# Layer norms from per-block statistics instructions in a four-layer graph network

**Trace summary.** The page is one execution under the profiler, slowest core; times in us unless marked ns, Lnnn a source line. Parts: engine busy times, 40 slices in busy tenths (PEclk is TensorE's granted clock), DMA queues, the critical chain, the costliest instruction groups (busy, mean ns, idle before and its releaser), DMA issues. The chain is left out here.

```text
span 6473.6 us, 79162 instructions
## 1 busy us (share of the span) xinstructions
PE 4486.8 (69%) x27812; PEld 3206.8 (50%) x27812; DVE 5090.3 (79%) x12501; ACT 2199.2 (34%) x3353; POOL 327.7 (5%) x170
## 2 busy tenths in 40 slices
PE   6996688888766435452678978575368888847982
PEld 2443377767656335442567867464222222216982
DVE  5887488888518888888888989895649999994875
ACT  2332567666411111111234444233041222214542
POOL 0000000000020000000001000000002022020000
PEclk9997799999889678777889999787689999978996
DMA  8552000000033112111212222112023333314850
GB/s 199 202 200 92 1 2 2 2 2 1 1 115 123 57 53 108 71 72 55 84 72 88 93 80 83 64 64 34 17 70 101 114 111 107 113 35 164 289 189 16
DMA packets 177849, 541.61 MB, mean 84 GB/s; under 512 B 20204, under 2 KB 62303, under 8 KB 177303
## 3 DMA queue, kind: packets, MB, share of 16 engines
q1 hardware_dynamic: 172246, 531.90, 23.7%
q0 software_dynamic: 5120, 3.97, 0.3%
HBM read 524.17 MB, written 11.56 MB: 83 GB/s over the span
## 5 line engine op out<-in xcount | busy, mean ns | idle before, releaser
L680 PE MATMUL ps<-ident,arena 125*125 125x125 f32 x3200 | 539.3, 302 | 863.9 <-DVEq L1186 863.9
L712 PE MATMUL ps<-arena 125*125 125x129 f32 x6400 | 834.5, 289 | 315.3 <-DMA arena<-in_adj_tiles 306.2
L1488 DVE SCALAR_TENSOR_TENSOR arena<-arena,pair 125x1000 f32<-125x1000 f32 x800 | 939.3, 1250 | 69.9 <-ACT arena L1451 69.9
L712 PEld LDWEIGHTS ps<-arena 125*125 125x125 f32 x6400 | 782.3, 199 | 387.1 <-DMA arena<-in_adj_tiles 302.5
L688 PE MATMUL ps<-arena,turned 125*125 125x129 f32 x6400 | 912.3, 290 | 8.0 <-ACT turned L794 8.0
L680 PEld LDWEIGHTS ps<-ident,arena 125*125 125x125 f32 x3200 | 469.5, 215 | 903.8 <-DVEq L1186 903.7
L1506 PE MATMUL ps<-arena 125*64 125x500 f32 x3200 | 763.4, 600 | 194.4 <-DVE arena L1488 194.4
L794 ACT ACTIVATE turned<-ps 125x500 f32<-125x500 f32 x800 | 465.3, 585 | 1268.9 <-PE ps L680 1268.5
L688 PEld LDWEIGHTS ps<-arena,turned 125*125 125x125 f32 x6400 | 838.7, 202 | 19.8 <-ACT turned L794 13.3
L1506 PEld LDWEIGHTS ps<-arena 125*64 125x64 f32 x3200 | 197.4, 137 | 757.4 <-DVE arena L1488 527.3
L1139 DVE SCALAR_TENSOR_TENSOR arena<-arena,wt 125x5000 f32<-125x5000 f32 x80 | 434.1, 5426 | 155.6 <-issue 155.6
(11 more groups left out here) (349 smaller groups left out, 6048.9 us busy)
## 6 DMA issues: line engine op xcount, KB each, us to landing
arena<-in_adj_wide SPq DMA_DIRECT2D x400, 500.0 KB, 4.5
arena<-in_adj_tiles SPq DMA_DIRECT2D x400, 488.3 KB
arena<-in_adj_wide SPq DMA_DIRECT2D x100, 1000.0 KB, 4.7
x_saved<-arena SPq DMA_DIRECT2D x2, 2240.0 KB
arena<-x_saved SPq DMA_DIRECT2D x2, 2240.0 KB
arena<-att_saved SPq DMA_DIRECT2D x1, 2257.5 KB
arena<-in_x SPq DMA_DIRECT2D x1, 2240.0 KB
arena<-in_h SPq DMA_DIRECT2D x1, 2240.0 KB
```

Of the source, the lines that this page charges most:

```text
L680: mm = pe.transpose(banks_turn[:, g % 2, c * P:(c + 1) * P], work[b % depth][:, j:j + P], ident[0:P, 0:P])
L712: mm = pe.matmul(acc_spread, ring[:, j * P:(j + 1) * P], values[:, j, :], start=(j == 0), stop=False)
L1488: v.scalar_tensor_tensor(out=weight(m).rearrange("p (g w) -> p g w", g=2), in0=rows(ERB + h * N + r * PASS, PASS).rearrange("p (g w) -> p ...
```

**Starting point.**

| what | value |
|---|---|
| median of 3 runs | 6468.54 us (6465.03 to 6469.6) |
| profiled execution | 6475.32 us, span 6473.6 us |
| PE busy | 4486.8 us (69%) |
| DVE busy | 5090.3 us (79%), 12501 instructions |
| ACT busy | 2199.2 us (34%) |
| mean granted TensorE clock | 0.867 |

**Computes.**

```python
N, F = 5000, 128
def _layernorm(x, axis=-1, eps=1e-05):
    m = jnp.mean(x, axis=axis, keepdims=True)
    v = jnp.var(x, axis=axis, keepdims=True)
    return (x - m) / jnp.sqrt(v + eps)

x = _layernorm(x + _L0_gnn_ref(x, adj, ...))    # label-masked, row-normalised adj @ x, mixed with h0
x = _layernorm(x + _L1_gnn_ref(x, adj, ...))    # 2 steps of R @ Xf and of top-p attention, then:
#     h = X + Z;  return (h - mu) / sqrt(var(h) + 1e-5) * ln_g + ln_b
x = _layernorm(x + _L2_gnn_ref(x, adj, ...))    # 4-head masked attention, silu, expmap
x = _layernorm(x + _L3_gnn_ref(x, adj, ...))    # masked attention and a GRU cell
```

**Modification.**

`layer_norm` takes the statistics of each block of 128 features with one `bn_stats` instruction per block, which writes six numbers for a partition (count, mean and sum of squared deviations of the even and of the odd elements), kept in 240 columns of `cols`. Mean and variance are put together from these with small operations on 40 columns. Subtracting the mean and scaling by the inverse deviation become one `tensor_scalar` per block, whose two scalars are columns. For the inner norm of the second layer the statistics instructions stand in `mix_in`, behind each group's addition. The scratch table for the squares is no longer used.

```diff
+        def halves_of(v, y, lo=0, hi=NB):
+            for b in range(lo, hi):
+                v.bn_stats(norm_parts[:, b, :], y[:, b, :])
+
+        def layer_norm(v, y, stat, s_var, s_std, n, known=False):
             mean, var = stat[:, 0:NB], stat[:, NB:2 * NB]
-            v.tensor_reduce(mean, y, AX.X, ALU.add)
+            if not known:
+                halves_of(v, y)
             v.drain()
-            v.tensor_scalar(mean, mean, 1.0 / F, None, ALU.mult)
+            part = lambda k: norm_parts[:, :, k:k + 1]
+            even, odd = part(1), part(4)
+            v.tensor_tensor(mean.unsqueeze(2), even, odd, ALU.add)
+            v.tensor_tensor(var.unsqueeze(2), part(2), part(5), ALU.add)
+            v.tensor_tensor(odd, odd, even, ALU.subtract)
             v.drain()
-            v.tensor_tensor(y, y, per_row(mean), ALU.subtract)
+            v.tensor_scalar(mean, mean, 0.5, None, ALU.mult)
+            v.tensor_tensor(even, odd, odd, ALU.mult)
+            v.tensor_scalar(var, var, 1.0 / F, LN_EPS, ALU.mult, ALU.add)
             v.drain()
-            v.tensor_tensor(sq, y, y, ALU.mult)
-            v.drain()
-            v.tensor_reduce(var, sq, AX.X, ALU.add)
-            v.drain()
-            v.tensor_scalar(var, var, 1.0 / F, LN_EPS, ALU.mult, ALU.add)
+            v.scalar_tensor_tensor(out=var.unsqueeze(2), in0=even, scalar=0.25, in1=var.unsqueeze(2),
+                                   op0=ALU.mult, op1=ALU.add)
             v.drain().then_inc(s_var, 1)
             v.wait_ge(s_std, n)
             v.reciprocal(var, var)
             v.drain()
-            v.tensor_tensor(y, y, per_row(var), ALU.mult)
+            for b in range(NB):
+                v.tensor_scalar(y[:, b, :], y[:, b, :], mean[:, b:b + 1], var[:, b:b + 1], ALU.subtract, ALU.mult)
             v.drain()
...
+        norm_parts = cols[0:P, 160:160 + 6 * NB].rearrange("p (b k) -> p b k", b=NB)
...
                     # mix_in, per group g of four blocks
                     for g in range(NG):
...
                         v.tensor_tensor(sums, hs, ps[0:P, g % 2, :].rearrange("p (c f) -> p c f", c=GC),
                                         ALU.add).then_inc(s_a, 1)
+                        v.wait_ge(s_a, g + 1)
+                        halves_of(v, nodes(out_at, FA)[:, :, 0:F], g * GC, (g + 1) * GC)
+                    v.drain()
...
                     # inner norm of the second layer
-                    layer_norm(v, y, nodes(VD, F), stat, s_var, s_std, 1)
+                    layer_norm(v, y, stat, s_var, s_std, 1, known=True)
```

More of the change, by code:

```diff
@@ L107, in spread @@
             return row.unsqueeze(1).broadcast_to([P, NB, F])
-        def layer_norm(v, y, sq, stat, s_var, s_std, n):
+        def halves_of(v, y, lo=0, hi=NB):
+            for b in range(lo, hi):
+                v.bn_stats(norm_parts[:, b, :], y[:, b, :])
+        def layer_norm(v, y, stat, s_var, s_std, n, known=False):
             mean, var = stat[:, 0:NB], stat[:, NB:2 * NB]
-            v.tensor_reduce(mean, y, AX.X, ALU.add)
+            if not known:
+                halves_of(v, y)
             v.drain()
-            v.tensor_scalar(mean, mean, 1.0 / F, None, ALU.mult)
+            part = lambda k: norm_parts[:, :, k:k + 1]
[3 more added lines that the diff above has]
+            v.tensor_tensor(odd, odd, even, ALU.subtract)
             v.drain()
-            v.tensor_tensor(y, y, per_row(mean), ALU.subtract)
+            v.tensor_scalar(mean, mean, 0.5, None, ALU.mult)
+            v.tensor_tensor(even, odd, odd, ALU.mult)
+            v.tensor_scalar(var, var, 1.0 / F, LN_EPS, ALU.mult, ALU.add)
             v.drain()
-            v.tensor_tensor(sq, y, y, ALU.mult)
-            v.drain()
-            v.tensor_reduce(var, sq, AX.X, ALU.add)
-            v.drain()
-            v.tensor_scalar(var, var, 1.0 / F, LN_EPS, ALU.mult, ALU.add)
+            v.scalar_tensor_tensor(out=var.unsqueeze(2), in0=even, scalar=0.25, in1=var.unsqueeze(2),
+                                   op0=ALU.mult, op1=ALU.add)
             v.drain().then_inc(s_var, 1)
@@ L323, in _ @@
                     prepare(v)
-                    layer_norm(v, y, nodes(scratch_at, F), stat, s_var, s_std, 1)
+                    layer_norm(v, y, stat, s_var, s_std, 1)
                     v.memset(nodes(target, FA)[:, :, F:FA], 1.0)
```

**Predicted.** VectorE alone was taken to bound the kernel in the norms. Four norms gaining 52 us and the fifth 20 sum to 72, or 59 at the single rate; with a little lost, 68, giving 6400 us, between 6386 and 6420.

**Effect.** Run time went down by 0.66%.

| what | before | after |
|---|---|---|
| median | 6468.99 us (6465.03 to 6469.6, 4 runs) | 6424.72 us (6422.0 to 6429.27, 4 runs) |
| ratio | | 0.9934, 95% interval 0.9916 to 0.9951 |
| profiled execution | 6475.32 us | 6426.05 us, span 6424.3 us |
| VectorE busy | 5090.3 us, 12501 instructions | 5048.5 us, 12901 instructions |
| mean granted TensorE clock | 0.867 | 0.87 |

The kernel became 44 us faster; 68 us were forecast, in a range whose upper end was 6420 us.

The account below looks back on a forecast made before the run.

Parts of the forecast that it names:

- Where VectorE alone bounds the kernel: In all five layer norms nothing else runs beside VectorE, so what a norm loses of its 29.1 us the end gains.
- The statistics pass: In each norm, 40 statistics instructions need 5.49 us plus 39 times 0.07 us, 8.2 us in all.
- The small operations behind it: In each norm, the columns between the two passes need about 2.4 us of small operations in place of 1.7.
- The statistics hidden in the mixing stage: In the fifth norm, statistics fit into VectorE's idle 2.81 us per group; norm 8.0 us plus 0.9, a gain of 20.
- The subtract-and-scale pass: In each norm, 40 instructions of 128 columns take 5.6 us if the double rate is kept, otherwise 8.2.
- the likeliest case: Scaling in the norms keeps the double rate, 5.6 us a norm; with a little lost, a gain of 68 us.
- the forecast sum of 72: Gain over five norms at the double rate: 52 us from four and 20 from the fifth.
- The worse case of 8.2 us: Scaling in each norm runs at the single rate, 8.2 us; the total gain is then 59 us.
- The rest of the program: Outside the norms no change was counted; what a norm loses the end gains.
- The way to the other side: Fixed cost near 0.4 us per statistics or scaling instruction adds some 119 us, ending near 6515; slower by over 0.2%: chance 0.01.

**Why the prediction was wrong.**

The kernel became faster because 40 statistics instructions (7.83 us) and 40 subtract-and-scale instructions (10.35 us) took the place of five passes of 5.49 us in each layer norm, and in the inner norm of the second layer 36 of the statistics instructions ran while VectorE waited for TensorE anyway. The direction and the place were right, the size was not: 6400 us were forecast, within 6386 to 6420, and 6424.7 us were measured, a gain of 44 us in place of 68.

**Where VectorE alone bounds the kernel.** Right. The forecast said that nothing runs beside a norm, so that what a norm loses the end gains. The five norms took 49.6 us less and the profiled executions' spans 49.3 us less; the closeness is in part luck, since stages with equal work were 5.4 us shorter in one place and 5.8 us longer in sum in four others.

**The statistics pass.** Right. Forecast 8.2 us for 40 instructions from the wide operation's rate and 0.07 us for each further instruction; measured 7.83 us, 0.196 each. The small operations behind it, forecast at 2.4 us, took 2.1 to 2.5. The Trainium skill, "Vector Engine (DVE) Microarchitecture Reference", section 5.2, "Measured stream behaviour on trn2", gives 1.0417 ns per column and about 75 ns per instruction; by that one of 128 columns would take an estimated 0.208 us, close to the trace.

**The statistics hidden in the mixing stage.** Right. The forecast hid the inner norm's statistics behind TensorE and left only the last group's in the way. TensorE kept the pace there; the stage grew by 1.00 us, forecast 0.9, and the inner norm fell from 29.09 to 12.55 us. With that stage's microsecond the gain was 15.5 us where 20 was forecast, and the scaling pass is what was missing.

**The subtract-and-scale pass.** This is the step that failed, and the main cause of the missing time. The forecast took 5.6 us a norm if the per-block form kept the double rate and 8.2 us if not, with 0.07 us fixed per instruction in both. It measured 10.35 us, 4.8 above the likeliest case, and 5 x 4.8 = 24 us of the forecast sum of 72 were gone. What remains is 48; the statistics, 0.4 us a norm quicker than forecast, bring it to the 49.6 that the norms gave. The double rate was kept. The worse case of 8.2 us was also short, and for a cause that did not occur. What was missed is that each scalar read from a column, here the mean and the inverse deviation, costs about 0.06 us in each instruction: the same 40 instructions took 10.34 us with two columns, 7.92 with one and 5.51 with two numbers, and with two columns as scalars 0.226, 0.259 and 0.328 us each at a width of 64, 128 and 256 elements, about 0.53 ns per element. The 0.07 us came from operations with no such operand and was carried over to ones with two. With one more such pass in all five norms, values unchanged, the kernel took 6466.4 us if the scalars were columns and 6446.3 us if they were numbers, against 6424.7 without it.

The Trainium skill, "DVE: scalar operands, raw-bit mode, write accounting and state across instructions", section 1, says that such an operand does not take up the second tensor stream; the slope of 0.53 ns per element with two of them agrees, half the 1.07 ns (5.49 us / 5120) of the single-rate passes.

The trace of before had it: operations on one element took 147 ns with a number, 197 to 205 with one column and 273 with two columns.

**What each half of the change brought.** The statistics brought nearly all. With them kept but subtraction and scaling left as two wide operations, the norms took only 3.3 us more than with the merged pass, where the forecast's prices give the merging 5 x (11.05 - 5.6) = 27 us.

**The rest of the program.** The forecast took it as fixed. The norms gave 49.6 us and the medians 44 (46 in a second timing, 6422.4 us). By the norms alone the kernel would have ended at 6419 us, just inside the forecast range; the other 5 us are within the noise (the interval of the ratio allows a gain of 32 to 54 us, and single executions of the kernel before spread from 6461 to 6478 us), and no run tells what they are. But the rest is not fixed when instructions are added: the kernel with the two wide operations kept took 6411.4 us, 13 less than the changed one, though its norms are longer. Its first attention stage took 1100.6 us and not 1110.0, with equal work. Forty-one more instructions at the very start of VectorE's program, where it waits anyway, did the same to the changed kernel: the stage went from 1109.7 to 1099.9 us in one trace of each, and the kernel's median from 6422.4 to 6414.4, though one of its five executions took 6423.6. The kernel before had 1109.3 us there, so this effect has little part in the 44 us; together with the spread between executions it is why the variants cannot be ranked by their times alone.

**The way to the other side.** The forecast said that the kernel would become slower if each short instruction had a fixed cost of about 0.4 us. Measured, beside the work by element, are 0.06 for the statistics and 0.19 for the scaling; it did not come true, but the fixed cost was where the error lay. (Nine groups of four hide 36 instructions and not the 40 of its sum, which moves its 119 us by about 1.)

**What to carry to other kernels.**

Count a VectorE instruction's column operands when its fixed cost is estimated: take the price from a row with the same kinds of operands, not only the same width. A fused operation cut into blocks of 128 columns with two column scalars (0.259 us) is hardly cheaper than two wide single-rate operations (2 x 5.49 / 40 = 0.275 us), whereas a block's statistics in one instruction (0.196 us) replace three wide passes. When variants differ by some 10 us in a kernel with long loops of short instructions, compare the changed stretch in the traces first; instructions added or left out elsewhere can move the whole by as much.

**What the runs showed of the hardware.**

- A column operand of a subtract-and-scale operation costs about 0.06 us per instruction: 0.138, 0.198 and 0.259 us at a width of 128 f32 with none, one and two. It leaves the double rate: with two, 0.226 us at 64 and 0.328 at 256. Whether the columns change from one instruction to the next made no difference (10.34 us for 40 both ways), and whether one or two arithmetic operations are done made no difference (7.92 us for 40 both ways).
- A statistics instruction over 128 f32 elements takes 0.196 us back to back: 0.137 by the single rate of the wide passes (128 x 5.49 us / 5120) and about 0.06.
- With 41 instructions added ahead of it, a stage of loops and branches with 814 us of VectorE work changed from 1109.7 to 1099.9 us; VectorE's idle time put down to "issue" fell from 134.7 to 117.7 us, and its waits for ScalarE rose from 8.4 to 17.7. The stage was shorter in all four traces with 117 to 119 us of issue waits (1099.8 to 1102.3 us) than in all four with 128 to 135 (1107.0 to 1110.0). That what stands ahead of the stage does it is shown; by what mechanism the traces don't tell.
